# Six more expert weight chunks cast in DRAM, eight of the pieces issued between the token scatters; a 64-row third tile; first score pieces one item later

## What was changed

The list of chunks cast in DRAM is now one of chunks instead of experts: the 24 of experts 2, 4 and 6, chunks 30 and 31 (the end of expert 3) and 44 to 47 (`w2` of expert 5). That makes 60 pieces instead of 48: 52 are issued before the scatters (8 among the first head splits, 42 in head pairs 0 to 5, one each in pairs 6 and 7) and 8 behind scatters 0 to 7. An expert's third tile is loaded by its 64 new rows only, into partitions 64 to 127; the other half of the three buffers is zeroed once by VectorE. The score pieces of the projection stage stand one to three items later.

```diff
@@ -18,8 +18,9 @@
 CAP, NSLOT, XW = 320, 16896, 1028
 RING, NCH = 7, EX * 8
 NPT = 8
-PRE = (2, 4, 6)
-NCV, CVW = len(PRE) * 16, 4
+
+PRE = [8 * e + j for e in (2, 4, 6) for j in range(8)] + [30, 31, 44, 45, 46, 47]
+NCV, CVW = len(PRE) * 2, 4
 
 
 
...
@@ -245,25 +246,25 @@
     PIECE_AT = {}
     for i in range(NP):
         g = PIECES[i][0] // 4
-        lo, hi = ((4, 6), (10, 18), (22, 32), (32, 47))[g]
+        lo, hi = ((5, 7), (11, 20), (25, 34), (35, 48))[g]
         of_g = [k for k in range(NP) if PIECES[k][0] // 4 == g]
         PIECE_AT.setdefault(lo + (hi - lo) * of_g.index(i) // len(of_g), []).append(i)
-    ROWS0 = {10: 0, 22: 1, 36: 2}
+    ROWS0 = {10: 0, 23: 1, 37: 2}
 
     def chunk_cols(n):
         return slice((n % 8) // 2 * 512, (n % 8) // 2 * 512 + 512)
+
+    def cast_weights(gp, i):
+        n, half = PRE[i // 2], i % 2
+        if i >= CVW:
+            gp.wait_ge(s_cv[i % CVW], 16 * (i // CVW))
+        gp.dma_start(wcb_h[i // 2, :, half * 4096:(half + 1) * 4096],
+                     w_h[n // 8, n % 8, :, half * 4096:(half + 1) * 4096]).then_inc(
+                         s_cv[i % CVW], 16)
 
     with nc.Block() as blk:
         @blk.gpsimd
         def _(gp):
-            def cast_weights(i):
-                e, j, half = PRE[i // 16], (i % 16) // 2, i % 2
-                if i >= CVW:
-                    gp.wait_ge(s_cv[i % CVW], 16 * (i // CVW))
-                gp.dma_start(wcb_h[i // 16, j, :, half * 4096:(half + 1) * 4096],
-                             w_h[e, j, :, half * 4096:(half + 1) * 4096]).then_inc(
-                                 s_cv[i % CVW], 16)
-
             cleared, split = 0, 16
 
             def split_heads(n):
@@ -329,15 +330,17 @@
             for n in range(4):
                 split_heads(n)
             for i in range(4):
-                cast_weights(i)
-            for n in range(4, 8):
+                cast_weights(gp, i)
+            for n in range(4, 6):
+                split_heads(n)
+            for i in range(4, 8):
+                cast_weights(gp, i)
+            for n in range(6, 8):
                 split_heads(n)
             load_wqk(2)
-            for i in range(4, 7):
-                cast_weights(i)
             for n in range(8, 16):
                 split_heads(n)
-            ncv = 7
+            ncv = 8
             for s in range(8 * NU):
                 c, u = divmod(s, NU)
                 g, h, kind, f = UNITS[u]
@@ -361,8 +364,8 @@
                 if u == 1 and c + 3 < 8:
                     gp.wait_ge(s_pj, 8 * (c + 1) + 8)
                     load_wqk(c + 3)
-                if u in (3, 9, 15, 20, 25, 30, 35) and ncv < NCV:
-                    cast_weights(ncv)
+                if (c < 6 and u in (3, 9, 15, 20, 25, 30, 35)) or (c, u) in ((6, 30), (7, 10)):
+                    cast_weights(gp, ncv)
                     ncv += 1
                 if c == 6 and u == 1:
                     gp.wait_ge(s_pj, 64)
@@ -647,7 +650,7 @@
                         z_out(n)
 
 
-    s_c2v = sem("consts2_cast")
+    s_c2v, s_third = sem("consts2_cast"), sem("third_tile_cleared")
     s_w2use = sem("w2_chunk_used")
     s_lv, s_rs = sem("log_var_done"), sem("rstd_done")
     s_omm, s_s1, s_bn, s_nm, s_x1 = (sem("o_mm"), sem("res_added"), sem("bn_step"),
@@ -678,8 +681,8 @@
     def w_arrived(n):
 
 
-        pre = n // 8 in PRE
-        k = sum(1 for m in range(n % RING, n + 1, RING) if (m // 8 in PRE) == pre)
+        pre = n in PRE
+        k = sum(1 for m in range(n % RING, n + 1, RING) if (m in PRE) == pre)
         return (s_wh if pre else s_w)[n % RING], 16 * k
 
 
@@ -712,6 +715,8 @@
                 gp.indirect_dma_start(
                     xs_h[:, :], bass.IndirectOffsetOnAxis(ap=slot_i[:, k:k + 1], axis=0),
                     x1t[k][:, :], None).then_inc(s_sc[k], 16)
+                if k < 8:
+                    cast_weights(gp, NCV - 8 + k)
                 if k == 8:
                     for b in range(2, 5):
                         gp.wait_ge(s_sc[b], 16)
@@ -723,7 +728,7 @@
             for e in range(EX):
                 for j in range(8):
                     n = 8 * e + j + RING
-                    if n < NCH and n // 8 not in PRE:
+                    if n < NCH and n not in PRE:
                         if j < 4:
                             gp.wait_ge(s_work, w_up(e) + 8 * j + 8)
                         elif j < 7:
@@ -740,7 +745,7 @@
         @blk.sync
         def _(s):
             for n in range(RING, NCH):
-                if n // 8 in PRE:
+                if n in PRE:
                     e, j = divmod(n - RING, 8)
                     if j < 4:
                         s.wait_ge(s_work, w_up(e) + 8 * j + 8)
@@ -748,10 +753,10 @@
                         s.wait_ge(s_w2use, 3 * e + j - 3)
                     else:
                         s.wait_ge(s_ymm, 3 * e + 3)
-                    i = 16 * PRE.index(n // 8) + 2 * (n % 8)
+                    i = 2 * PRE.index(n)
                     for half in range(2):
                         s.wait_ge(s_cv[(i + half) % CVW], 16 * ((i + half) // CVW + 1))
-                    s.dma_start(wring[n % RING], wcb_h[i // 16, n % 8]).then_inc(
+                    s.dma_start(wring[n % RING], wcb_h[i // 2]).then_inc(
                         s_wh[n % RING], 16)
 
         @blk.tensor
@@ -915,7 +920,7 @@
                 xr = XRb[e % 3]
                 a.dma_start(xr[:, 0:2, :], xs_h[e * S:e * S + 256, :].rearrange(
                     "(t p) d -> p t d", p=128)).then_inc(s_xr[e % 3], 16)
-                a.dma_start(xr[:, 2, :], xs_h[e * S + CAP - 128:e * S + CAP, :]).then_inc(
+                a.dma_start(xr[64:128, 2, :], xs_h[e * S + 256:e * S + CAP, :]).then_inc(
                     s_xr[e % 3], 16)
 
             def tokens_out(e):
@@ -1030,6 +1035,12 @@
             v.wait_ge(s_cnt, 2)
             v.tensor_copy(cmaxi[:, :], cmaxf[:, :]).then_inc(s_cnt, 1)
             v.wait_ge(s_cnt, 3)
+
+
+            v.wait_ge(s_sc[7], 16)
+            for b in range(3):
+                v.memset(XRb[b][0:64, 2, :], 0.0).then_inc(s_third, 1)
+            v.wait_ge(s_third, 3)
 
             def cast_rows(e):
                 v.wait_ge(s_xr[e % 3], 32 * (e // 3 + 1))
```

More of the change, by code:

```diff
@@ L111, in build_nc @@
     out_h = nc.dram_tensor("out", [S, Dm], F32, kind="ExternalOutput")
-    wcb_h = nc.dram_tensor("wcb", [len(PRE), 8, 128, 8192], BF16, kind="Internal")
+    wcb_h = nc.dram_tensor("wcb", [len(PRE), 128, 8192], BF16, kind="Internal")
     xs_h = nc.dram_tensor("xs", [NSLOT, XW], F32, kind="Internal")
```

## What the kernel has to compute

```python
q, k, v = (einsum('bsd,hda->bhsa', x, W) + b for W, b in ((Wq, bq), (Wk, bk), (Wv, bv)))
p = softmax(where(causal, q @ k.T / 8, -1e5))
x = layernorm(x + einsum('bsha,had->bsd', p @ v, Wo) + bo)
probs = softmax(x @ w_router);  sel = argmax(probs);  wgt = probs[sel]
for e in range(8):
    y = relu(x @ w1[e] + b1[e]) @ w2[e] + b2[e]
    out += where(sel == e, wgt, 0) * y
return layernorm(x + out)
```

## The kernel as it stood

| what | before |
|---|---|
| time, median of 3 runs | 1559.94 us |
| the profiled execution: its own time | 1558.49 us |
| its span, slowest core (all cores: 1535.7 to 1557.1) | 1557.1 us |
| TensorE matmul busy | 1339.3 us (86%) |
| VectorE, ScalarE, GpSimd busy | 620.3, 660.5, 261.9 us |
| issue to landing, median: a chunk read as f32 / a piece of the cast / a chunk from `wcb` | 28.2 / 37.8 / 24.6 us |

### One profiled run, no edit

One profiled execution on the slowest core, in us unless ns is written; L12 is line 12 of the kernel. 1 busy time (PEld: TensorE's weight loads), 2 busy tenths in 40 slices (PEclk: granted clock), 3 DMA queues, 4 the chain that ended last, 5 costly groups with the idle time before them and its releaser, 6 DMA issues.

```text
span 1557.1 us, 23374 instructions; the slowest of 8 cores (1535.7 to 1557.1 us)
## 1 busy us (share of the span) xinstructions
PE 1339.3 (86%) x7504; PEld 684.8 (44%) x7504; DVE 620.3 (40%) x1182; ACT 660.5 (42%) x1034; POOL 261.9 (17%) x584
## 2 busy tenths in 40 slices
PE   3989899899899888777772999969999999999995
PEld 1334444444444443323331646436464646455552
DVE  6234777777777778305653003002020303030211
ACT  0222777777777877863331413104050403122220
POOL 3112433333333331100111001001000101000100
PEclk9999999999999999989975899989999999999997
DMA  9927999999999999923564999999999999989950
GB/s 145 128 32 97 129 119 112 111 115 110 116 110 114 108 115 168 177 51 124 96 109 128 198 173 186 237 309 215 173 201 301 283 172 185 274 295 168 174 109 23
DMA packets 31481, 240.92 MB, mean 155 GB/s; under 512 B 4728, under 2 KB 4856, under 8 KB 16128
## 3 DMA queue, kind: packets, MB, share of 16 engines
q0 software_dynamic: 20832, 163.66, 70.0%
q1 hardware_dynamic: 5616, 57.31, 12.1%
q10 hardware_dynamic: 4912, 18.40, 4.4%
HBM read 365.17 MB, written 75.55 MB: 283 GB/s over the span
## 4 chain that ended last, share of the span: by engine, by line
PE 38%; another core or an unknown queue 5%; DVE 4%; issue 3%; ACT 2%; DMA 1%; ACTq 0%; DVEq 0%; POOL 0%; POOLq 0%
PE ps_all L847 19%; PE ps_all L830 12%; PE ps_all L798 4%; DVE arena L1058 1%; PE ps_all L763 1%; DVE arena L968 1%; PE ps_all L795 1%; DVE arena L969 1%; DVE arena L1013 1%; PE ps_all L840 1%; DMA xs<-arena 1%; DMA arena<-xs 1%; ACT arena L925 0%; ACT arena L883 0%
## 5 line engine op out<-in xcount | busy, mean ns | idle before, releaser
L598 DVE TENSOR_REDUCE arena<-ps_all 128x1 f32<-128x512 f32 (+1 forms) x512 | 334.7, 672 | 154.7 <-PE ps_all L436 117.6
L847 PE MATMUL ps_all<-arena 128*128 128x512 bf16 x1536 | 336.7, 382 | 10.3 <-DMA arena<-w 10.3
L939 ACT ACTIVATE arena<-ps_all,arena 128x320 bf16<-128x320 f32 x256 | 133.7, 526 | 452.2 <-PE ps_all L830 446.9
L577 ACT ACTIVATE arena<-ps_all 128x1024 bf16<-128x1024 f32 x320 | 278.0, 892 | 107.5 <-PE ps_all L461 105.2
L830 PE MATMUL ps_all<-arena 128*128 128x320 bf16 x2048 | 287.8, 302 | 18.6 <-ACT arena L939 17.6
L436 PE MATMUL ps_all<-arena 128*128 128x512 bf16 (+3 forms) x640 | 210.8, 349 | 46.5 <-DVE arena L598 30.5
L830 PEld LDWEIGHTS ps_all<-arena 128*128 128x128 bf16 x2048 | 200.5, 99 | 105.8 <-issue 25.5
L847 PEld LDWEIGHTS ps_all<-arena 128*128 128x128 bf16 x1536 | 150.4, 98 | 196.1 <-issue 19.3
L461 PE MATMUL ps_all<-arena 128*128 128x512 bf16 (+3 forms) x640 | 173.0, 353 | 17.4 <-ACT arena L577 17.4
L408 PE MATMUL ps_all<-arena 128*128 128x512 bf16 x512 | 137.3, 382 | 33.2 <-DMA arena<-xt 15.9
L477 PE MATMUL ps_all<-arena 128*128 128x512 bf16 (+3 forms) x640 | 152.9, 355 | 0.2
(11 more groups left out here) (124 smaller groups left out, 1012.8 us busy)
## 6 DMA issues: line engine op xcount, KB each, us to landing
arena<-w POOLq DMA_DIRECT2D x40, 2048.0 KB, 28.2
wcb<-w POOLq DMA_DIRECT2D x48, 1024.0 KB, 37.8
arena<-wcb SPq DMA_DIRECT2D x24, 2048.0 KB, 24.6
arena<-xs ACTq DMA_DIRECT2D x8, 1028.0 KB, 22.8
arena<-x ACTq DMA_DIRECT2D x11, 512.0 KB, 9.6
xs<-arena SPq DMA_DIRECT2D x8, 514.0 KB, 25.8
arena<-xs ACTq DMA_DIRECT2D x8, 514.0 KB, 36.2
arena<-wqk POOLq DMA_DIRECT2D x8, 512.0 KB, 35.1
```

The costliest lines, as they stand in the source:

```text
L577: a.activation(PT[s % NPT][:, 0:w], ps_st[s % 2][:, 0:w], AF.Exp, bias=0.0, scale=1.0).then_inc(s_ex, 1)
L598: v.reduce_max(MX[gg % 2][:, j, 1 - h, p:p + 1], ps_s[n % 2][:, 0:w], AX.X).then_inc(s_sr, 1)
L847: ii = t.matmul(ps_y[q][:, half * 512:(half + 1) * 512], hT[:, fc, o:o + 128], ring8(n)[:, fc % 8, half * 512:(half + 1) * 512], start=Fal ...
L939: a.activation(hT[:, fc, :], work_f32(w)[:, 0:CAP], AF.Relu, bias=b1s[:, e, fc:fc + 1], scale=1.0).then_inc(s_wev, 1)
```

## Measured

The kernel now needs 3.5% more time.

The changed kernel takes 1614.56 us (median of 3 runs, 1611.45 to 1614.92) against 1559.94 us: ratio 1.0348, 95% interval 1.0306 to 1.0389, so some 3.5% slower. The profiled execution's slowest core has a span of 1609.7 us, all cores lie between 1603.9 and 1609.7 us. It is core 0 here and was core 4 before; all eight cores of the changed kernel show the same picture (a table at the end of the experiments has their means).

What follows compares the result with a forecast made beforehand. The prediction took TensorE as nearly always busy in the expert stage except one place losing some 20 us, with a DMA backlog. Its terms, 5 + 1 + 1 + 1.5 - 2, made about 7 us less: 1553 us, range 1538 to 1567.

Steps and rivals of the forecast that it cites:

- the cost of the pieces, put at 2 us: Behind the scatters: eight pieces cost 73 us of all engines, 44 us idle, remaining backlog counted as 2 us lost.
- the way to the other side: Pieces share the scatters' queue, backlog remains at 837 us, last scatter lands 15 us later: about 1568 us; slower, chance 0.16.
- 64 rows less for each of four experts, put at 5 us in expert 1: Wait for an f32 weight chunk in expert 1: 1.05 MB less loaded before it, 4 to 6 us less DMA work.
- The load of the rows between routing and experts, 1 us: Between routing and experts: the load of the rows, 8.32 us on the chain, should lose 1 us.
- Six chunks cast beforehand, 0 to 3 us in the experts: Experts 3 and 5: six newly cast chunks come after the gap in expert 1, so give only 0 to 3 us.
- Later score pieces, 1 us: Projection stage: score pieces placed later save perhaps 1 us more.
- The prediction's other case: The slower outcome: pieces share the scatters' queue, last scatter lands 15 us later, about 1568 us; slower by over 0.5%, chance 0.16.

## Review

### Why the prediction was wrong

The main cause of the measured outcome: eight casts of 1 MB from DRAM to DRAM were put into the stage in which the tokens are scattered. They fill the 16 DMA engines, and the last scatter, on which the experts wait, lands 69 us after its issue instead of 9. With these pieces alone taken out again the kernel took 1553.88 us instead of 1614.56; so the pieces cost 61 us. The rest of the change gained 4 to 5 us on the kernel before, 1559.26 us on that chip (ratio 0.9975, interval 0.9950 to 1.0000).

**The step that failed: the cost of the pieces, put at 2 us.** The prediction reckoned 73 us of engine time for the eight pieces, from the 9 us of a piece in attention, and set the 44 us against it in which the engines were idle from 700 to 780 us. It took it that later scatters would work off the remaining 29 us before the last one landed, and put 2 us for that without a sum. As the way to the other side it named this very backlog, at 15 us. The mechanism was right, the size far off. What the packets of the slowest cores showed:

- The free time was there, but less of it by 780 us: some 15 of the 44 us lie before 728 us, when no scatter and so no piece behind one had been issued (DMA share 0.48, the last number but one):

```profile
700.00:728.00 28.00, 20.68 (x110) 8.48 (x110) 14.42 (x36) 8.69 (x15) 0.00 (x0) 0.91 0.48 144
```

- Over the whole stage, from the first scatter to the landing of the last, there were 118 us, of which 56 were in use, so 62 us were free. 73 us of pieces would have been 11 us too many even without any other mistake; the prediction never made that sum.
- A piece cost 11 us of engine time in this stage, not 9: together 88 us, 15 more.
- The scatters themselves got dearer, and this was the largest part: 66.3 us of engine time instead of 28.3, 38 more. A row of 4112 bytes took 518 ns in the mean instead of 221 (in the mean of all cores 490 instead of 232, which makes 33 us). The prediction took the cost of work already there as fixed.

11 + 15 + 38 make 64 us; 6 us less went to the other loads, which leaves 58 us, and the stretch grew from 118 to 176 us.

**Is it the order in the queue?** The prediction's other case said that the pieces share the scatters' queue. That is at most a part of it: with eight copies of the same traffic on SyncE's queue, and no piece among the scatters, the kernel still took 44 us more than with none. With only four pieces it took 19 us more than with none.

**64 rows less for each of four experts, put at 5 us in expert 1.** Borne out in kind, somewhat smaller. TensorE's waits for weights in expert 1, in the mean of all cores, fell from 9.2 us to 5.4 us without the pieces and to 4.7 us with them. With the whole tile put back they were 8.5 us and the expert stage took 3.4 us more; the kernel took 5.5 us more, a difference no larger than its uncertainty.

**The load of the rows between routing and experts, 1 us.** It didn't come: 8.32 us before, 8.42 us without the pieces, 9.17 us with them.

**Six chunks cast beforehand, 0 to 3 us in the experts.** Nothing came of them. The DMA engines did get less to do. These are two stretches of 90 us before, and the same part of the expert stage, 56 us later, in the changed kernel (TensorE's busy time is the third number, the DMA share the last but one):

```profile
1240.00:1330.00 90.00, 87.17 (x536) 50.54 (x534) 12.40 (x18) 24.08 (x49) 6.47 (x9) 1.00 1.00 183
1330.00:1420.00 90.00, 87.19 (x515) 48.78 (x516) 13.31 (x24) 22.42 (x44) 4.88 (x6) 0.98 0.94 262
```

```profile
1296.00:1386.00 90.00, 85.99 (x516) 48.67 (x520) 12.80 (x21) 23.56 (x46) 4.35 (x5) 0.98 0.96 246
1386.00:1476.00 90.00, 87.25 (x503) 48.63 (x506) 12.80 (x21) 20.15 (x41) 4.87 (x6) 0.98 0.73 193
```

The share fell from 1.00 and 0.94 to 0.96 and 0.73, while TensorE was busy for 86 to 87 us of each 90 us before and after, so it had hardly been waiting there. With four of the six read as f32 again, together with the pieces that cast them, the expert stage took no longer (692.6 us in the mean of all cores, 694.6 us with all six).

**Later score pieces, 1 us.** GpSimd's last selection of attention stands at 675.6 us instead of 683.4 us, but the first scatter was issued at 726.4 us instead of 728.9. Most of what was gained there was lost again in the change of stage, where TensorE waits 8.1 us instead of 2.7. What that wait consists of wasn't tried. Without the pieces the experts began at 852.5 us in the mean of all cores, against 852.2 us before: nothing of the 1 us arrived.

### What to carry to other kernels

A stage whose DMA engines are half idle has room for background transfers only up to the landing of the transfer that the next stage waits for: sum the engine time of everything in that stretch, from the moment at which the background work can start, and reckon that the transfers already there get dearer as well (here 2.1 times in the mean of all cores). Another queue didn't protect the urgent transfers here. And before paying for less DMA work in a stage, look whether its compute engine waits for DMA at all: six chunks made lighter here gave nothing, in stretches where TensorE was already busy for 87 us of 90. Compare means of all cores too: without any added work, a scatter row took between 176 and 379 ns from core to core.

### What the runs showed of the hardware

A scatter row of 4112 bytes took 176 to 379 ns of a DMA engine's time, as the mean of a core, in kernels without added transfers, and 389 to 536 ns while transfers from DRAM to DRAM ran, whether these were four casts, eight casts, or eight plain copies on another queue. Four casts made it as dear as eight did (470 and 490 ns in the mean of all cores). Half of the rows took at most 160 to 173 ns on every core of every one of them; a minority of over 1 us makes the difference.

Sharing the engines with other transfers of the same core isn't needed for it: in one kernel without added transfers, a core whose engines carried practically nothing but scatter rows for 18 us had them full at about 790 ns a row, while another core moved more rows at the same time in less than half of the engine time. That points to something outside the core's own engines, such as the memory, into which all eight cores scatter at that time; no run here shows which.

By the Trainium skill, page "DMA: Bandwidth & Descriptors", section "Queues, rings and completion order", an engine serves the queues that have work in turn, a packet of several descriptors from each. No run here shows the order of service.
